# A graph and attention layer on one core: seven tiles of the first head prepared inside the attention block, and two blocks of the second layer joined

## The edit

Two things are changed. First, the tiles `work` of the sums are now allocated ahead, and hold the four q tiles and the first k tile of attention. Once the last step of attention has read a tile (`FREE_AFTER`), VectorE makes there the exponents of the first head's tiles 0, 1, 2 and 4 and adds the log counts of 0, 2 and 4; an accumulating DMA adds those of tile 1, and ScalarE takes the exponential of tile 0. The logs come a little closer together, VectorE instead of ScalarE copies the last heads out, and the block no longer waits for the store of them. Second, `second_scores` is gone: its work stands at the head of `second_layer`, where the first row of scores is spread to all partitions before the score columns are made, ScalarE instead of VectorE keeps the columns, VectorE scales them only behind the fourth head, and masks, heads and mix weights are asked for in another order.

```diff
+class Opened:
+    MADE, ADDED, WEIGHTS, BY_DMA = (0, 1, 2, 4), (0, 2, 4), (0,), (1,)
+    MADE_AT, ADDED_AT = {44: (0, 4), 46: (1,), 48: (2,)}, {45: (0,), 47: (4,), 49: (2,)}
+    FREE_AFTER = {0: 1, 4: 1, 1: 2, 2: 3}
 # attend
-    LOGS = [UNITS - 2 * T + 2 * t for t in range(T)]
+    LOGS = [UNITS - 2 * T + 7 * t // 4 for t in range(T)]
...
-                sp.dma_start(oT_dram[step], oT[step % 2][:, :, :]).then_inc(heads_stored[step % 2], 16)
+                sp.dma_start(oT_dram[step], oT[step % 2][:, :, :]).then_inc(heads_stored[step % 2] if step < STEPS - 1 else last_heads, 16)
...
             for t in range(T - 2):
+                if t == T - 3:
+                    for j in opened.BY_DMA:
+                        pool.wait_ge(first_made[j], 1)
+                        pool.wait_ge(logs_scaled, j + 1)
+                        pool.dma_start(QK[j][0:R, :], L[:, j, :], accum_op=ALU.add).then_inc(first_added[j], 16)
                 pool.wait_ge(guess_ready, t + 1)
...
-            heads_out(UNITS // JJ - 1)
+            for j in opened.WEIGHTS:
+                act.wait_ge(first_added[j], 1)
+                act.activation(QK[j][0:R, :], QK[j][0:R, :], ACT.Exp, bias=as2[:, j, 0:1]).then_inc(first_weights, 1)
+            act.wait_ge(first_weights, len(opened.WEIGHTS))
...
+            def first_exponents(j):
+                dve.wait_ge(shift_loaded[0], 16)
+                dve.wait_ge(s_done, 2 * (UNITS - PER + opened.FREE_AFTER[j] * JJ))
+                dve.scalar_tensor_tensor(QK[j], shift_rows[0][:, 0, :], as8[:, j, 0:1], shift_rows[0][:, 1, :], ALU.add, ALU.max)\
+                   .then_inc(first_made[j], 1)
+            def first_log_counts(j):
+                dve.wait_ge(first_made[j], 1)
+                dve.tensor_tensor(QK[j][0:R, :], QK[j][0:R, :], L[:, j, :], ALU.add).then_inc(first_added[j], 1)
...
+            q = UNITS // JJ - 1
+            dve.wait_ge(pv_done, UNITS)
+            dve.tensor_copy(oT[(STEPS - 1) % 2][:, PAIRS - 1, :], p_o[q % 2][:, 0:P2]).then_inc(o_out, 1)
 # gat_sums
-            for j in range(LA):
-                exponents(0, 0, j)
+            if READY:
+                dve.sem_inc(exponents_ready, READY)
+                dve.sem_inc(logits, len(opened.ADDED))
+            for j in range(READY, LA):
+                exponents(0, 0, j, 1 + (READY > 0 and j + 1 in opened.MADE))
 # second_layer, with what second_scores did
+            for k in range(K):
+                turn(k)
+            late_heads_back()
+            pe.wait_ge(T_act, K)
+            pe.wait_ge(T_vec, K)
             for b in range(3):
-                c0, c1 = b * BANK, min((b + 1) * BANK, N)
-                last = pe.matmul(p_row[:, c0:c1], ident[0:2 * H, 0:1].to_broadcast([2 * H, 128]), a_src[0][0:2 * H, c0:c1], start=True, stop=True)
-            last.then_inc(first_row, 1)
+                score_rows(b)
+            spread_first_row()
+            score_columns()
...
+                    if h < LOT:
+                        dve.wait_ge(col_out, 1)
+                        dve.tensor_scalar(as8[0:R, :, :], adcol[:, :, 0:H], 1.0 - SLOPE, None, ALU.mult)
+                        link(dve.tensor_scalar(as2[:, :, :], adcol[:, :, 0:H], SLOPE, None, ALU.mult))
                     shift_columns(dve, link, adcol, peaks, z, nm, cols, h - LOT + 1, h + 1, H)
```

More of the change, by code:

```diff
@@ L482, in keep_qk @@
                 act.wait_ge(qk_done, 4 * u + r + 1)
-                act.activation(QK[:, 2 * r:2 * r + 2, u * P2:(u + 1) * P2],
-                               p_qk[r % 2][:, 0:2 * P2].rearrange("p (m n) -> p m n", m=2), ACT.Copy).then_inc(qk_out, 1)
+                for j in range(2):
+                    last = act.activation(QK[2 * r + j][:, u * P2:(u + 1) * P2], p_qk[r % 2][:, j * P2:(j + 1) * P2], ACT.Copy)
+                last.then_inc(qk_out, 1)
             def keep_h1(t, n):
@@ L825, in attend @@
         nm, cols = sb("neg_max_1", [R, T, H]), sb("shift_columns_1", [R, T, H, 2])
-        rows, tiny, minus_big = shift_rows[1][0:2 * H, 0, :], sb("tiny", [R, 1]), sb("minus_big", [R, 1])
+        small = sb("tiny_and_minus_big", [R, 2])
+        rows, tiny, minus_big = shift_rows[1][0:2 * H, 0, :], *(small[:, i:i + 1] for i in range(2))
         p_s = [ps(f"p_scores{i}", [R, BANK]) for i in range(4)]
@@ L880, in _ @@
             for i in range(2):
[L881 removed]
+                sp.wait_ge(heads_stored[i], 16 * len(range(i, STEPS - 1, 2)))
                 sp.wait_ge(mask_stored[i], 32 * (T // 2))
@@ L920, in _ @@
                 pool.wait_ge(x_stored[i], 16 * (T // 2))
+            for j in opened.BY_DMA:
+                pool.wait_ge(first_added[j], 16)
         @block.scalar
@@ L1049, in at_step @@
                         scale_log(t)
+                for j in opened.MADE_AT.get(d, ()):
+                    first_exponents(j)
+                for j in opened.ADDED_AT.get(d, ()):
+                    first_log_counts(j)
             self_loops(0)
@@ L1210, in gat_sums @@
         if first:
-            h1_dram, pair0, w2, W2 = first
+            h1_dram, pair0, w2, W2, last_heads, opened = first
             h1_loaded, w2_loaded = sem("h1_loaded"), sem("w2_loaded")
             s.sems.begin_at(16, *rows_loaded)
+            READY = 3
+            assert opened.MADE[:READY] == tuple(range(READY))
+            EARLY = opened.BY_DMA
         else:
+            READY, EARLY = 0, ()
             mix_dram, gnn_bias, ffn_b1, ffn_b2, f, ident, cols = ffn
@@ L1294, in pair @@
                     for j in range(T):
-                        if j + LA < T:
+                        if first and i == 0 and READY and j + LA in opened.MADE:
+                            pass
+                        elif j + LA < T:
                             exponents(u, i, j + LA)
@@ L1298, in pair @@
                             exponents(u + i, 1 - i, j + LA - T)
-                        if j in BY_VECTOR:
+                        if j in BY_VECTOR and not (first and i == 0 and READY and j in opened.ADDED):
                             plus_log_count(h, j)
@@ L1313, in _, with pair @@
         def _(pool):
-            with pool.Fori(0, PAIRS) as u:
+            def pair(u, first=False):
                 for i in range(2):
                     for j in BY_DMA:
+                        if first and i == 0 and j in EARLY:
+                            continue
                         pool.wait_ge(exponents_ready, (2 * u + i) * T + j + 1)
@@ L1319, in _, with exp @@
                         pool.dma_start(p[j], logs[:, j, :], accum_op=ALU.add).then_inc(added[j], 16)
+            if READY:
+                pair(0, first=True)
+            with pool.Fori(1 if READY else 0, PAIRS) as u:
+                pair(u)
         @block.scalar
         def _(act):
-            def exp(h, j):
-                if j in BY_DMA:
+            def exp(h, j, first=False):
+                if j in EARLY:
+                    if not first:
+                        act.wait_ge(added[j], 16 * h)
+                elif j in BY_DMA:
                     act.wait_ge(added[j], 16 * (h + 1))
@@ L1339, in pair @@
                     for j in range(T):
-                        exp(2 * u + i, j)
+                        if not (first and i == 0 and READY and j in opened.WEIGHTS):
+                            exp(2 * u + i, j, first and i == 0)
                         if j >= T // 2 and not (first and i == 0):
@@ L1353, in _ @@
                     act.activation(late_rows[:, t0 * R:t1 * R], p_o[1][b + 1][0:2 * LOT, 0:(t1 - t0) * R], ACT.Copy).then_inc(late_out, 1)
+            if READY:
+                act.sem_inc(weights, len(opened.WEIGHTS))
             pair(0, first=True)
@@ L1522, in second_layer, with sb, ps @@
     STEPS = T // 2
+    SIDES, HALF_ROW = 2, 64
+    H1_TAIL = 240
+    BANKS = [(4 * b, min(4 * b + 4, T)) for b in range(3)]
+    CB = [(t0 * R, (t1 - t0) * R) for t0, t1 in BANKS]
     columns = haug.rearrange("p a t (e w) -> p t a e w", e=2)
-    CB = [(4 * b, min(4 * b + 4, T)) for b in range(3)]
     with ExitStack() as ctx:
+        def sb(name, shape, dt=F32):
+            return ctx.enter_context(nc.sbuf_tensor(name, shape, dt))
+        def ps(name, shape):
+            return ctx.enter_context(nc.psum_tensor(name, shape, F32))
         sem = s.sems.new
-        junk = [ctx.enter_context(nc.sbuf_tensor(f"see_2_junk{i}", [R, N], BF16)) for i in range(2)]
-        WC = ctx.enter_context(nc.sbuf_tensor("mix_w_centred", [128, KC, D], F32))
-        rows = rows_room[0:2 * LOT, :]
+        junk = [sb(f"see_2_junk{i}", [R, N], BF16) for i in range(2)]
+        WC = sb("mix_w_centred", [128, KC, D])
+        sb("end_of_h1", [R, H1_TAIL])
+        b1c, stat, mv = sb("b1_columns", [128, K]), sb("late_mix_stat", [R, 2, 6]), sb("late_mix_mean_var", [R, 2, 2])
+        rows, a_src = spare[0][0:2 * H, :], spare
+        lot_room = rows_room[0:2 * LOT, :]
+        late_heads = spare[1][:, 0:KC * 2 * R].rearrange("p (k r) -> p k r", k=KC)
```

(116 more changed lines are left out.)

212 lines of the change are left out of this document (73 added, 139 removed).

## What the kernel has to compute

```python
xn = layernorm(x)
# graph attention, twice (C = 128, then C = 64 channels a head); relu between, log_softmax behind
h = (xn @ W).reshape(N, heads, C)
a_src, a_dst = einsum('nhc,hc->nh', h, att_src), einsum('nhc,hc->nh', h, att_dst)
e = leaky_relu(a_src[src] + a_dst[dst], 0.2)
m = segment_max(e, dst)
ex = exp(e - m[dst])
out = segment_sum(h[src] * (ex / segment_sum(ex, dst)[dst])) + bias
# linear attention of the "mix" branch
dots = einsum('bhid,bhjd->bhij', q, k) * 64 ** -0.5
mix = layernorm(relu(dots) @ v, gamma, beta) @ w_out + b_out
x = x + graph + mix
x = x + moe(layernorm(x))      # 64 experts, top 2
```

## Baseline

| what | value |
|---|---|
| median of 3 runs | 1082.46 us (1080.91 to 1087.48) |
| the profiled execution | 1084.86 us, span 1083.2 us |
| PE busy | 1007.0 us (93%) |
| DVE busy | 837.6 us (77%) |
| ACT busy | 494.3 us (46%) |
| POOL busy | 242.0 us (22%) |
| granted TensorE clock, mean | 0.965 |

### One profiled run, no edit

One profiled execution on the slowest core, in us unless ns is written; L12 is line 12 of the kernel. 1 busy time (PEld: TensorE's weight loads), 2 busy tenths in 40 slices (PEclk: granted clock), 3 DMA queues, 4 the chain that ended last, 5 costly groups with the idle time before them and its releaser, 6 DMA issues. The chain is left out here.

```text
span 1083.2 us, 17878 instructions
## 1 busy us (share of the span) xinstructions
PE 1007.0 (93%) x6765; PEld 759.4 (70%) x6765; DVE 837.6 (77%) x1180; ACT 494.3 (46%) x781; POOL 242.0 (22%) x331
## 2 busy tenths in 40 slices
PE   5999899998999999948999998999978999998796
PEld 4766566655566666648999998344448999998563
DVE  4539788605479996589999982599999999993945
ACT  1212212224466666845767674111115766675542
POOL 3020202003235884421112110011002112210040
PEclk9999999998999999979999999899988999999889
DMA  7210201007164100379999983455519999994003
GB/s 244 79 39 24 73 20 58 20 28 252 53 176 115 55 18 29 118 167 246 217 232 202 223 185 90 147 150 141 146 45 233 213 196 196 216 247 93 1 1 95
DMA packets 44268, 137.62 MB, mean 127 GB/s; under 512 B 7182, under 2 KB 12734, under 8 KB 41402
## 3 DMA queue, kind: packets, MB, share of 16 engines
q0 software_dynamic: 15728, 62.57, 28.3%
q1 hardware_dynamic: 25684, 68.73, 20.6%
q10 hardware_dynamic: 2794, 5.50, 1.5%
HBM read 65.77 MB, written 19.81 MB: 79 GB/s over the span
## 5 line engine op out<-in xcount | busy, mean ns | idle before, releaser
L1371 PE MATMUL p_sums<-h,work 125*125 x1400 | 159.3, 276 | 4.7 <-ACT work L1328 4.7
L1371 PEld LDWEIGHTS p_sums<-h,work 125*125 125x125 f32 x1400 | 158.0, 190 | 5.0 <-issue 5.0
L1371 PE MATMUL p_sums<-h,counts_then_work 125*125 x1400 | 157.3, 274 | 1.6 <-ACT counts_then_work L1328 1.6
L1371 PEld LDWEIGHTS p_sums<-h,counts_then_work 125*125 125x125 f32 x1400 | 155.9, 188 | 1.8 <-issue 1.8
L959 ACT ACTIVATE relu_scores<-p_scores 125x500 f32<-125x500 f32 x200 | 103.3, 593 | 80.5 <-PE p_scores L1086 80.5
L1328 ACT ACTIVATE counts_then_work<-counts_then_work,a_src_times_slope 125x1250 f32<-125x1250 f32 x80 | 106.7, 1336 | 69.0 <-DMA counts_then_work<-weights_then_logs 38.2
L1328 ACT ACTIVATE work<-work,a_src_times_slope 125x1250 f32<-125x1250 f32 x80 | 104.6, 1333 | 52.9 <-DVE work L1277 40.8
L1272 DVE SCALAR_TENSOR_TENSOR work<-weights_then_shift_rows,a_src_times_rest 128x1250 f32<-128x1250 f32 x80 | 118.6, 1516 | 5.0 <-POOLq L46 4.8
L1272 DVE SCALAR_TENSOR_TENSOR counts_then_work<-weights_then_shift_rows,a_src_times_rest 128x1250 f32<-128x1250 f32 x80 | 118.6, 1512 | 0.3
L1086 PE MATMUL p_scores<-qk 64*125 64x250 f32 x800 | 100.6, 391 | 3.3 <-PEq L689 2.8
L1100 PE MATMUL p_heads<-relu_scores,v 125*64 125x250 f32 x800 | 95.4, 380 | 0.0
(11 more groups left out here) (286 smaller groups left out, 1402.3 us busy)
## 6 DMA issues: line engine op xcount, KB each, us to landing
counts_then_work<-weights_then_logs POOLq DMA_DIRECT2D x48, 625.0 KB, 8.4
weights_then_shift_rows<-shift_rows SPq DMA_DIRECT2D x16, 1250.0 KB, 7.1
work<-weights_then_logs POOLq DMA_DIRECT2D x32, 625.0 KB, 8.2
weights_then_logs<-a_src_rows SPq DMA_DIRECT2D x8, 625.0 KB, 14.7
h_rows<-weights_then_logs SPq DMA_DIRECT2D x10, 451.5 KB
counts_then_work<-a_src_rows SPq DMA_DIRECT2D x7, 625.0 KB, 6.5
h<-h_rows SPq DMA_DIRECT2D x3, 1128.8 KB
weights_x<-in_L_mix_w_qkv ACTq DMA_DIRECT2D x3, 1024.0 KB, 16.8
```

The source lines that it names most:

```text
L1371: last = pe.matmul(p_o[i][d // PB][0:R, d % PB * OW:(d % PB + 1) * OW], p[j][0:R, d * R:(d + 1) * R], values, start=j == 0 and d % PB == 0 ...
```

## On the chip

Faster: a run takes 0.89% less time than it did.

The changed kernel takes 1075.24 us (median of 8 runs) against 1084.17 us for the kernel before, run beside it: a ratio of 0.9911, 95% interval 0.9891 to 0.9932. That is 8.9 us between the medians, 9.6 us by the ratio, 7 to 12 us by the interval. One of the eight runs fell in a slow state (1730.46 us at a clock of 0.557), and the ratio is taken from the other seven. The forecast was 1069.5 us, -13 us, so it was 3 to 4 us too much. The time lies inside the stated range, 0.8 us from its upper end, and the ratio lies on the "within 1%" side, which had been given 0.29 against 0.68 for more than 1%; the interval reaches over both.

What follows compares the result with a forecast made beforehand. The prediction took two boundaries to matter: attention's end, with TensorE and VectorE nearly full in the sums behind it, and layer 2's VectorE chain; 1082.5 - 10 - 3 = 1069.5 us, range 1064 to 1076 us.

Steps and rivals of the forecast that it cites:

- -10 us for the sums: Start of layer 1's sums: tiles made ahead let the first matmul start near 466.5 instead of 477.34 us, less 1 us.
- -3 us for the joined block: Layer 2's largest scores: first pass starts near 692 instead of 695.48 us, -3.4 us, less 0.4 for scaling columns.
- The wait at the barrier: End of attention: TensorE's 13.84 us idle shrinks, with the barrier at about 466 us and first matmul at about 466.5.
- the wait for the last store: Attention's end: the store is no longer waited for, so the barrier is expected at about 466 us.
- only just: Attention's last step, VectorE busy 5.08 of 10 us: the moved passes fit, barely, as the shift rows must have landed.
- the fourth tile's transfer: First head of the sums: the fourth tile still needs its DMA, for which 1 us was taken off the gain.
- The 7.28 us: First head of the sums in the kernel before: its last tile was said to come 7.28 us late by DMA.
- A head start only counts if VectorE gets it too: Layer 1's sums: TensorE and VectorE are nearly full, 20.00 and 19.64 of 20 us, so both need the head start.
- seven passes, some 10 us: Layer 1's sums: seven VectorE passes of about 1.45 us each leave them for attention's last step.
- The way to the other side: Attention and sums: added passes delay the barrier several microseconds, transfers pace the sums; ends near 1084 us, no separate chance given.

## Afterwards

### Why the direction was right and the size too large

**The main cause.** The gain comes from two boundaries at which engines waited. Measured from attention's last matmul, the sums of layer 1 end after 192.92 us instead of 199.17 us (-6.25 us); from there the first pass over the largest scores of layer 2 starts after 28.59 us instead of 32.81 us (-4.22 us); the chain behind it is 0.44 us longer (113.61 against 113.17 us) and everything later is equal (274.56 against 274.55 us). That makes -10.0 us, and 9 to 10 us were timed. Each part was also run alone: the tiles made ahead, without the joined block, gave a ratio of 0.9923, the joined block without them 0.9961. The forecast had -10 us for the sums and -3 us for the joined block; -6.25 us and -3.8 us came. So the error is in the first term, the second was a little small, and the sum looks closer than its terms. That the time still fell inside the range, 0.8 us from its end, owes something to this.

**The wait at the barrier: right in kind, too large by 2.3 us.** The forecast had TensorE begin the sums 10.8 us sooner, 3 us behind attention. In the trace it waits 5.34 us instead of 13.84 us, so 8.5 us less. The step that failed is the placing of the barrier: the forecast took off the wait for the last store and let the added VectorE passes fit "only just", but did not ask what they do to GpSimd, which must finish its part of the same block. Its steps on a single column take 0.19 us alone and 1.27 to 1.41 us beside VectorE's 1250-column passes at the end of this block, and its last one ends 2.6 us behind attention's last matmul, where it ended 0.9 us behind it before. In the six traces in which tiles are made ahead, the next block's first transfer is issued 2.46 to 2.54 us after GpSimd's last step. VectorE's own last instruction ends 0.3 us ahead of that step in the changed kernel (463.06 against 463.33 us), but it is not what holds the barrier: with only tile 0 made ahead the first transfer came 1.30 us behind VectorE's last instruction, and here it comes 2.81 us behind it. In the kernel before, that distance from GpSimd's last step is 2.64 us, but there the block also waited for the last store, until 466.6 us. By GpSimd alone it would have ended near 466.9 us (an estimate: 464.41 us and 2.5 us), so dropping the store's wait was worth next to nothing by itself. A kernel with GpSimd's steps moved away from this boundary was not run. With the log-count passes of two tiles put back in the sums the wait fell to 3.01 us, with the passes of tile 2 put back to 2.91 us, and with only tile 0 made ahead to 1.96 us. The Trainium skill, SBUF — State Buffer, in its section on who interferes with whom, says that a VectorE instruction with two SBUF inputs contends with a GpSimd instruction that reads SBUF; the step lengths here agree, as 0.19 us became about the length of a VectorE pass.

**What the first head gives back: named, but mis-sized.** The forecast took 1 us for the fourth tile's transfer. The first head takes 31.84 us instead of 29.25 us, so 2.6 us come back. TensorE waits 2.57 us for the fourth tile, whose transfer is issued 2.4 us behind the block's first transfer and needs 8.6 us until the exponential can start; two shorter waits follow, of 0.65 and 1.25 us. That is 4.5 us of waits, where the kernel before had one of 3.16 us for its last tile. (The 7.28 us that the forecast took for that tile's lateness are ScalarE's idle time, not TensorE's.) The other 1.3 us are slower matmuls, for the most part by TensorE's clock: the later heads take 22.0 us for their 200 matmuls, at a granted clock of 1.00, and beyond that and the waits the first head loses 5.4 us in the changed kernel and 4.1 us before. In the changed kernel the clock is 0.50 to 0.53 from 466 to 472 us, behind the barrier, and 0.62 and 0.50 from 478.3 to 482 us, behind the wait for the fourth tile; before, it is 0.50 from 477.3 to 482 us. The forecast had no term for the clock. Without any contention the transfer would be little faster: that of tile 1, which now runs in attention while the queues are empty, takes 7.9 us to land.

**"A head start only counts if VectorE gets it too": true in the sums, but lost again at the barrier.** This was the ground for pricing seven passes, some 10 us, at full worth. With only tile 0 made ahead, so that five of the seven passes and one accumulating transfer go back to the sums, the sums end 192.85 us behind attention; in the changed kernel, run beside it, they end 192.85 us behind it too. Counted from TensorE's first matmul of the sums, the passes do help: 187.51 us against 190.89 us. But 7.4 us of passes and the transfer bring 3.4 us there, and the barrier takes the same 3.4 us back (a wait of 5.34 against 1.96 us). With the log-count passes of two tiles put back the sums take 188.66 us and the wait 3.01 us, so they end 1.25 us sooner than in the changed kernel. VectorE's high share of busy time in the sums misled: from the fourth head on TensorE runs without a wait, 11.0 us for each 100 matmuls, before the change and after it.

**The joined block: right, and larger than forecast.** -3.4 us were forecast for the start of the first pass, +0.4 us for the scaling moved into the chain. The start came 5.25 us nearer to the last rows (1.79 us instead of 7.04 us), the scaling cost 0.4 us. The missing term is TensorE's clock. Before, the granted clock was 0.51 from 690 to 700 us, the lower of its two levels (1.2 of 2.4 GHz), and the spreading of the first row took 4.50 us; in the changed kernel it runs from 679.45 to 682.00 us, at a clock of 1.00, and takes 2.55 us. A window of the kernel before (us, PE, PEld, DVE, ACT, POOL, PEclk, DMA share, GB/s):

```profile
690.00:700.00 10.00, 9.19 (x12) 3.97 (x13) 5.04 (x10) 0.00 (x0) 0.25 (x1) 0.51 0.80 264
```

and three of the changed kernel:

```profile
679.40:682.00 2.60, 2.60 (x11) 1.29 (x9) 0.40 (x1) 0.37 (x1) 0.00 (x0) 1.00 0.11 15
682.00:684.00 2.00, 2.00 (x13) 1.47 (x12) 1.77 (x3) 0.30 (x1) 0.00 (x0) 0.88 0.25 91
684.00:686.00 2.00, 2.00 (x4) 0.70 (x3) 2.00 (x3) 0.00 (x0) 0.00 (x0) 0.50 0.60 238
```

The changed kernel's clock falls as well, to 0.50 from 684 us, though TensorE is busy all through. What joining did was to bring the spreading ahead of that fall; why the clock falls there was not tried. The Trainium skill, TensorE: Matmul & The Clock Gate, in its part on the clock gate, gives the same two levels and says that idling brings the lower one. The traces agree on the levels, and on idling at attention's end, where the clock is 1.00 up to the wait of 13.84 us and 0.50 behind it; at the spreading it falls in the changed kernel without idling.

Against the gain stands about 1 us more for turning the rows, also at a lower clock (0.50 from 658 to 662 us): the rows are out 26.80 us behind the sums instead of 25.77 us. With the tiles made ahead and without the joined block it is 26.79 us, with the joined block alone 25.76 us, so all of it comes with the first part.

**The way to the other side** was that the added passes hold attention up and transfers pace the sums. Attention itself was not held up: from 450 to 460 us TensorE is busy 10.00 of 10 us as before. The rest of it came true in small: 2.3 us at the barrier, through GpSimd, and 2.6 us in the first head.

### What to carry to other kernels

When work is moved ahead of a barrier, ask of every engine when it reaches the barrier, not only of those that do the work: here GpSimd, slowed by VectorE's passes, set it. Work made ahead is worth something behind the barrier (3.4 us for 7.4 us of passes here), but it pays only as far as it does not move the barrier: the versions that moved two passes fewer ended the sums 1.25 and 1.4 us sooner. Then look for the first tile that comes by a slow transfer. Joining two blocks saves the idle time, and may bring a short matmul stretch ahead of a fall of the clock; read the granted clock on both sides before counting on it.

### What the runs showed of the hardware

One-column steps on GpSimd went from 0.19 us to between 1.27 and 1.46 us beside VectorE passes of 1250 columns with two inputs in SBUF, which take about 1.5 us themselves. At this boundary 2.46 to 2.54 us passed from GpSimd's last step to the next block's first transfer, in six traces; TensorE's first matmul there is put down to GpSimd's semaphore work, and what it is made of was not tried. An accumulating transfer of 610 KB took 7.9 us to land with nearly nothing else under way. TensorE's granted clock fell from 1.00 to 0.50 in waits, but also while TensorE was busy, from 682 to 686 us of the changed kernel.
